# Cross-attention exponentials over three PSUM banks in place of two, value products in two column halves

### What does this kernel compute?

```python
scores = jnp.einsum('bhqd,bhkd->bhqk', Q, K) / jnp.sqrt(jnp.float32(D_K))
attn = jax.nn.softmax(scores, axis=-1)
out = jnp.einsum('bhqk,bhkd->bhqd', attn, V)
```

### What does the change do?

A unit is one head's bank of a step; there are 832. An exponential now takes three units in the order of the list, so there are 278. The six score banks become two triples. `pr` keeps 12 units. The value products of a step are issued in two halves of 256 query columns; after the scores of exponential x, TensorE issues halves until 3(x-2)//2 are done. A step counts in `s_pv` after its second half.

```diff
+            UNITS = 4 * GR * NB
+            EXPS = -(-UNITS // 3)
+            pr_at = pr[:].rearrange("p s j n -> p (s j) n")
+            def exp_of(step):
+                return (4 * step + 3) // 3
...
-                            act.wait_ge(s_sc, p + 1)
-                            if step >= 3:
-                                act.wait_ge(s_pv, step - 2)
-                            act.activation(pr[0:rows, step % 3, 2 * e:2 * e + 2, :], psum[0:rows, b:b + 2, :], ACT.Exp).then_inc(s_ex, 1)
...
+                def exponential(x):
+                    act.wait_ge(s_sc, x + 1)
+                    units = range(3 * x, min(3 * x + 3, UNITS))
+                    free = units[-1] // 4 - 2
+                    if free > 0:
+                        act.wait_ge(s_pv, free)
...
+                    act.activation(pr_at[0:rows, units[0] % 12:units[0] % 12 + len(units), :],
+                                   psum[0:rows, units[0] % 6:units[0] % 6 + len(units), :], ACT.Exp).then_inc(s_ex, 1)
...
+                def scores(x):
+                    if x > 1:
+                        pe.wait_ge(s_ex, x - 1)
+                    for u in range(3 * x, min(3 * x + 3, UNITS)):
+                        step, j = divmod(u, 4)
...
+                        for r in range(0, rows, 32):
+                            part = min(32, rows - r)
+                            mm = pe.matmul(psum[r:r + part, u % 6, :], k_op[0:SHIFT + 1, h, kt * P + r:kt * P + r + part],
+                                           q_op[0:SHIFT + 1, h, :], start=True, stop=True)
+                    mm.then_inc(s_sc, 1)
+
+                def weighted(half):
+                    step, part = divmod(half, 2)
...
+                    cols = slice(part * BLK // 2, (part + 1) * BLK // 2)
+                    if part == 0:
+                        pe.wait_ge(s_ex, min(exp_of(step), EXPS - 1) + 1)
+                        if kt == 0:
+                            pe.wait_ge(s_os, 4 * i + g)
                     for j in range(4):
+                        mm = pe.matmul(psum[32 * j:32 * j + 32, 6, cols], v_pad[0:rows, kt, 4 * g + j, :], pr_at[0:rows, (4 * step + j) % 12, cols],
+                                       start=kt == 0 and part == 0, stop=kt == KT - 1, skip_group_check=True)
+                    if part == 1:
+                        mm.then_inc(s_pv, 1)
...
+                def attention():
+                    halves = begun = 0
+                    for x in range(EXPS):
+                        scores(x)
+                        while halves < min(3 * (x - 2) // 2, 2 * GR * NB):
+                            weighted(halves)
+                            halves += 1
+                        while begun < GR * NB and exp_of(begun) <= x:
+                            beside(*divmod(begun, GR))
+                            begun += 1
+                    while halves < 2 * GR * NB:
+                        weighted(halves)
+                        halves += 1
```

More of the change, by code:

```diff
@@ L1277, in _ @@
                 sp.dma_start(y_rows[N:N + P], x2r[:, 1]).then_inc(s_zout, 16)
-                with sp.Fori(0, NB - 1) as i:
+                for i in range(NB - 1):
                     for g in range(4):
-                        sp.wait_ge(s_sc, 2 * GR * i + 2 * KT * (g + 1))
+                        sp.wait_ge(s_sc, exp_of(GR * i + KT * (g + 1) - 1) + 1)
                         load_query_parts(sp, i + 1, g)
@@ L1304, in next_w2 @@
                     load_w2(e, a, new)
-                sp.wait_ge(s_sc, 2 * GR * NB)
+                sp.wait_ge(s_sc, EXPS)
                 for a in range(2):
@@ L1404, in weights, with exponentials @@
                     act.activation(wx[:], wx[:], ACT.Exp).then_inc(s_exp, 1)
[L1406 to L1410, removed]
-                            act.wait_ge(s_sc, p + 1)
-                            if step >= 3:
-                                act.wait_ge(s_pv, step - 2)
[L1414 to L1417, removed]
-                            act.activation(pr[0:rows, step % 3, 2 * e:2 * e + 2, :], psum[0:rows, b:b + 2, :], ACT.Exp).then_inc(s_ex, 1)
-                        if n == 25 and not first:
+                def exponential(x):
[4 more added lines that the diff above has]
+                        act.wait_ge(s_pv, free)
+                    if x == 2:
+                        act.wait_ge(s_qp2, NB)
+                    rows = max(min(P, KEYS - u // 4 % KT * P) for u in units)
+                    act.activation(pr_at[0:rows, units[0] % 12:units[0] % 12 + len(units), :],
+                                   psum[0:rows, units[0] % 6:units[0] % 6 + len(units), :], ACT.Exp).then_inc(s_ex, 1)
+                def exponentials():
+                    done = 0
+                    for step in range(GR * NB):
+                        while done <= exp_of(step) and done < EXPS:
+                            exponential(done)
+                            done += 1
+                        i, n = divmod(step, GR)
+                        if n == 25 and i > 0:
                             deviations(i - 1)
-                        if n == 35 and not first:
+                        if n == 35 and i > 0:
                             weights(i - 1)
@@ L1432, in _ @@
                 act.wait_ge(s_shift, NB)
-                steps(0, True)
-                for i in range(1, NB):
-                    steps(i, False)
+                exponentials()
                 last_inverse()
@@ L1690, in _ @@
             def _(pe):
-                def scores(i, n):
+                def scores(x):
[3 more added lines that the diff above has]
+                        step, j = divmod(u, 4)
+                        i, n = divmod(step, GR)
+                        g, kt = divmod(n, KT)
+                        if kt == 0 and j == 0:
+                            if i == 0:
+                                keys_in(pe, g)
+                            pe.wait_ge(s_qop[g], 16 * (NPR + 1) * (i + 1))
+                        h = 4 * g + j
+                        rows = min(P, KEYS - kt * P)
+                        for r in range(0, rows, 32):
[3 more added lines that the diff above has]
+                    mm.then_inc(s_sc, 1)
@@ L1716, in weighted @@
                     for j in range(4):
-                        mm = pe.matmul(psum[32 * j:32 * j + 32, 6, :], v_pad[0:rows, kt, 4 * g + j, :], pr[0:rows, (GR * i + n) % 3, j, :],
-                                       start=kt == 0, stop=kt == KT - 1)
-                    mm.then_inc(s_pv, 1)
+                        mm = pe.matmul(psum[32 * j:32 * j + 32, 6, cols], v_pad[0:rows, kt, 4 * g + j, :], pr_at[0:rows, (4 * step + j) % 12, cols],
+                                       start=kt == 0 and part == 0, stop=kt == KT - 1, skip_group_check=True)
@@ L1777, in key_lengths, with beside @@
                     mm.then_inc(s_cps, 1)
[L1779 to L1788, removed]
-                            key_lengths()
[L1790 to L1804, removed]
+                def beside(i, n):
+                    if i == 0:
+                        if n == 5:
+                            key_lengths()
+                        return
+                    j = i - 1
+                    if n == 6:
+                        output(j, 0)
+                    elif n == 9:
+                        output(j, 1)
+                    elif n == 18:
+                        residual_turned(j, 0)
+                    elif n == 20:
+                        residual_turned(j, 1)
+                    elif n == 23:
+                        logits(j)
+                    elif n == 37:
+                        counts(j)
+                def attention():
[11 more added lines that the diff above has]
+                        halves += 1
                 prepare_tensor(pe)
@@ L1809, in _ @@
                 pe.wait_ge(v_set, 6)
[L1810 to L1813, removed]
+                attention()
                 last_output()
```

### Where does the old version spend its time?

How to read it: one execution, slowest core, us unless ns; L and a number is a source line. 1 busy time by engine, 2 the same in 40 slices (tenths; PEclk the granted TensorE clock), 3 DMA queues, 4 the chain that set the end, 5 groups by cost and what they waited for, 6 DMA issues and landing times.

```text
span 1326.3 us, 29857 instructions
## 1 busy us (share of the span) xinstructions
PE 1235.4 (93%) x10812; PEld 828.2 (62%) x10812; DVE 418.3 (32%) x840; ACT 670.4 (51%) x1218; POOL 373.9 (28%) x402
## 2 busy tenths in 40 slices
PE   7899999959999999999991899999999999999995
PEld 2456555423333333333331799999999999999994
DVE  2687786711322432343243111111111111111111
ACT  3432443449998999998970223333232333323231
POOL 1331340000000140140146334333343433334331
PEclk9999999979999999999995999999999999999998
DMA  6111111860000100100024564647323712526223
GB/s 234 42 34 50 36 39 27 148 147 19 21 14 29 42 14 30 40 16 7 28 107 181 198 196 133 204 127 275 76 36 95 232 33 40 160 61 203 36 36 80
DMA packets 51122, 116.84 MB, mean 88 GB/s; under 512 B 11521, under 2 KB 34641, under 8 KB 43713
## 3 DMA queue, kind: packets, MB, share of 16 engines
q1 hardware_dynamic: 32674, 90.73, 21.3%
q0 software_dynamic: 18368, 24.98, 9.7%
HBM read 203.98 MB, written 23.07 MB: 171 GB/s over the span
## 4 chain that ended last, share of the span: by engine, by line
PE 71%; ACT 2%; SPq 2%; issue 2%; DMA 2%; DVE 1%; POOL 1%; POOLq 0%; DVEq 0%; ACTq 0%
PE psum L1833 21%; PE psum L1841 20%; PE psum L1717 13%; PE psum L1706 12%; ACT pr L1418 2%; PE psum L1824 1%; POOL slot_rows L1348 1%; SPq L804 1%; PE psum L1731 1%; DMA shifts<-shift 1%; SPq L860 1%; PE psum L1760 0%; PE psum L1854 0%; SPq L871 0%; PE psum L1751 0%
## 5 line engine op out<-in xcount | busy, mean ns | idle before, releaser
L1418 ACT ACTIVATE pr<-psum 128x1024 f32<-128x1024 f32 (+1 forms) x416 | 383.3, 1074 | 43.1 <-PE psum L1706 43.1
L1446 ACT ACTIVATE q_room<-psum,arena 128x128 f32<-128x128 f32 x632 | 180.7, 368 | 422.1 <-PE psum L1833 422.1
L1833 PEld LDWEIGHTS psum<-q_room,arena 128*128 128x128 f32 x2528 | 294.5, 192 | 5.7 <-issue 0.9
L1833 PE MATMUL psum<-q_room,arena 128*128 128x128 f32 x2528 | 295.2, 275 | 1.2 <-DVE q_room L1662 1.2
L1841 PE MATMUL psum<-arena,q_room 128*128 128x256 f32 x1264 | 285.7, 379 | 0.0
L1841 PEld LDWEIGHTS psum<-arena,q_room 128*128 128x128 f32 x1264 | 234.1, 190 | 28.6
L1717 PE MATMUL psum<-pr,v_pad 128*32 128x512 f32 (+1 forms) x1664 | 223.0, 604 | 2.4 <-ACT pr L1418 1.8
L1706 PE MATMUL psum<-q_room,arena 97*32 97x512 bf16 (+1 forms) x3264 | 220.4, 380 | 0.9 <-DVE v_pad L993 0.6
L1368 POOL DMA_INDIRECT y_rows<-q_room,idx x79 | 125.6, 1590 | 301.1 <-DVE q_room L1671 262.0
L1706 PEld LDWEIGHTS psum<-q_room,arena 97*32 97x32 bf16 (+1 forms) x3264 | 95.7, 96 | 164.3 <-issue 119.7
L1669 DVE TENSOR_TENSOR yb<-psum,arena 128x256 f32<-128x256 f32 x79 | 33.5, 424 | 251.9 <-PE psum L1841 251.9
(11 more groups left out here) (226 smaller groups left out, 933.8 us busy)
## 6 DMA issues: line engine op xcount, KB each, us to landing
arena<-in_f_w_dram SPq DMA_DIRECT2D x81, 1028.0 KB
arena<-in_f_w_dram SPq DMA_DIRECT2D x81, 1024.0 KB
q_room<-q_parts SPq DMA_DIRECT2D x96, 64.0 KB
arena<-k_parts SPq DMA_DIRECT2D x24, 200.1 KB, 11.1
ekd<-ek SPq DMA_DIRECT2D x128, 32.0 KB, 2.0
q_parts<-outs SPq DMA_DIRECT2D x12, 256.0 KB, 9.9
k_parts<-kp SPq DMA_DIRECT2D x12, 208.0 KB, 2.3
y_rows<-ctx_t POOLq DMA_DIRECT2D x4, 512.0 KB, 3.6
```

Of the source, the lines that this page charges most:

```text
L1418: act.activation(pr[0:rows, step % 3, 2 * e:2 * e + 2, :], psum[0:rows, b:b + 2, :], ACT.Exp).then_inc(s_ex, 1)
L1446: act.activation(hid[:, a, f, :], psum[:, 2 * a + b, (f % 4) * P:(f % 4 + 1) * P], ACT.Gelu, bias=w1[:, a, KD * F + f:KD * F + f + 1]).the ...
L1833: mm = pe.matmul(psum[:, 2 * a + b, (f % 4) * P:(f % 4 + 1) * P], w1[:, a, k * F + f * P:k * F + (f + 1) * P], xgt[:, a, k, :], start=k == ...
```

### How fast was the old version?

| | |
|---|---|
| median of 3 runs | 1328.02 us (1326.54 to 1328.37) |
| profiled execution | 1328.11 us, span 1326.3 us |
| first and last exponential (L1418) start | 264.2 and 686.4 us |
| exponentials, 416 of two banks | 383.3 us busy, mean 1074 ns each |
| PE busy in 395 to 487 us, scores / value products | 49.73 / 50.32 us |
| products of the block before, on PE, in 391 to 487 us | L1731 4.0, L1760 2.0, L1751 1.3, L1768 and L1769 0.4 each |
| start of the router's exponential (L1404), once in each of blocks 1 to 3 | 451.2 first, 657.4 last |
| copy of bank 6 on VectorE (L1460), 16 of them | 692 ns each, from 308.3 to 688.7 us |

### Faster or slower?

The kernel now needs 3.8% more time.

| | before | after |
|---|---|---|
| median | 1327.3 us (1326.54 to 1328.37) | 1377.86 us (1374.4 to 1382.45) |
| ratio after to before | | 1.0382 (95% interval 1.0359 to 1.0405) |
| profiled execution, span | 1326.3 us | 1372.6 us |
| copies of bank 6 (L1460, now L1470), first to last start | 308.3 to 688.7 us | 311.5 to 733.7 us |

The change makes the kernel 50.6 us slower. The profiled execution is the fastest of the four timed ones (1374.4 us). Of the 46.3 us that its span grew, 45.0 lie between the start and the last copy of bank 6 (733.7 less 688.7), so nearly the whole loss lies there; the first copy comes 3.2 us later and the other 41.8 come between the copies, in the attention stage. The granted clock from 311 to 680 us was 1.00 in both profiles, so the clock does not explain the difference.

A forecast was written before the change was run, and what follows sets the result against it. The prediction took a loop of waits between ScalarE and TensorE to bind at 2.0 us a step against 1.83: plus 35 to 40 us, less 7 hidden, plus 2 of bank 6 waits, near +30, so 1358 us, range 1336 to 1372.

The forecast's parts named there:

- The rates: ScalarE bounds the undisturbed steps at 1.83 us; exponentials of 1536 columns, about 1.29 us each, take 1.72 a step.
- The loop: In the attention steps, scores of x wait for exponential x-2, and exponential x for value products mostly issued after those scores.
- the size of the loop: Four exponentials, or three steps, take 6.1 us, 2.0 a step against 1.83: 35 to 40 us over 195 steps.
- The hidden products: The room that the loop leaves on TensorE hides perhaps 7 us of the products beside the steps.
- The ends of the groups: Waits for the copy of bank 6 give back about 2 us.
- The first group: The loop's cost was summed over the 195 steps after the first group only.
- strongest case for a faster kernel: Answers quicker or overlapping, loop doesn't bind; steps at TensorE's rate, 0.08 us shorter, less 5 us: 1317 us; faster: 0.12.

### Why the forecast went the right way and fell short

The main cause of the 50.6 us (1377.86 us after against 1327.3 before, ratio 1.0382) is the wait of exponentials for space in `pr`. The space comes free with value products that TensorE issues behind the scores of the same exponential, and those scores wait for the exponential two earlier. So ScalarE and TensorE take turns in a loop that took 6.24 us for three steps (a step is one tile of 128 keys for four heads; 208 in all). With room in `pr` for 15 units in place of 12 (a unit is one head's part of a step), and nothing else changed, the kernel took 1328.17 us, 1.0002 of the kernel before.

- **The rates.** The forecast said that ScalarE sets the pace before, at 1.83 us a step, and that wider exponentials would save ScalarE time, to 1.72 a step. The direction holds, the size doesn't: with the wait removed the exponentials of 1536 columns follow each other 1.33 us apart and a step takes 1.79 us. The column had been priced at 0.73 ns from two unlike kinds, exponentials of 1024 columns and activations of 128.
- **The loop.** The forecast expected the two engines to wait for each other in a loop, and named its parts: the exponential, the scores, one half or a pair of halves (a half is a step's value products for 256 of the 512 query columns), back to the exponential. The chain of waits after shows these pieces in this order, with the wait for `s_pv`, the count of steps whose value products are done, in it. With the value products ahead of the scores and nothing else changed the kernel took 1348.6 us, so 29 of the 50.6 us came back by the order alone. With value products undivided it took 1397.85 us, and the loop grew from 6.24 to 6.66 us.
- **The step that failed: the size of the loop.** The forecast put the loop at 6.1 us for three steps, "2.0 a step", and at 35 to 40 us over the 195 steps after the first 13. It measured 6.24 us, 2.08 a step. A group of 13 steps (the time from one copy of bank 6 to the next) took 23.73 us in block 0 before, 1.825 a step, so 195 x (2.08 - 1.825) is 50 us. The chain after shows where: TensorE answered 0.04 us after an exponential's end and not 0.07; but from the start of the scores to the next exponential it was 0.83 + 0.49 + 0.08 = 1.40 us with one half (1.33 forecast) and 0.83 + 0.92 + 0.08 = 1.83 with a pair (1.77 forecast). The forecast's parts add up to 6.14, or 42 us over 195 steps; it then shortened 6.14 to 6.1 and 6.1 / 3 to 2.0, and a hundredth of a microsecond in the step is 2 us here.
- **The hidden products.** The forecast let the idle time of TensorE hide 7 us of the products of the block before. By the times of the groups it hid more. The four groups of block 1 took 103.1 us before, 8.1 over four undisturbed groups of 23.73; after, they took 114.2, only 4.3 over four of 27.47, the mean of block 0. That is 3.8 in block 1; the same count gives 4.8 in block 2 and 5.7 in block 3, where the last group takes only 24.82 us. Together it is 14 us.
- **The ends of the groups.** The forecast had 2 us for the waits for the copy of bank 6, which must be read out before the next group's value products overwrite it. TensorE's idle time before value products, ended by that copy, is 6.0 us. A pair of halves can straddle the end of a group with no scores in between. A group of 13 steps takes 27.2 to 27.9 us in block 0, 2.11 a step and not 2.08, which is 6 us over 195 steps.
- **The first group.** It was left out of the sum. Its copy starts 3.2 us later (311.5 against 308.3), and as late with room for 15 units (311.8), so it is late without the wait for space too. Value products are now issued further behind their exponentials, but the granted clock also differs there (0.77 before, 0.68 after, from 264 to 290 us); which of them it is was not tried.

Together these give the growth up to the last copy of bank 6: 50 + 6 - 14 + 3 = 45 us. The loop was 10 to 15 us larger than forecast, and that twice as much was given back, 14 us and not 7, made up for about half of this by chance.

The forecast's strongest case for a faster kernel was that the loop doesn't bind and steps fall to TensorE's 1.74 to 1.76, for 1317 us. With room for 15 units, so without the loop, the kernel came to 1328.17, not 1317: what ScalarE saves a step (1.825 to 1.79 is 7 us over 195) is given back. The copies of bank 6 span 376.5 us there against 380.4, 3.9 less, and begin 3.5 later. In block 0 nothing is left of the saving: three groups take 71.15 us there (311.83 to 382.98) against 71.18 before. Part of it goes at the ends of the groups: around the copy at 311.83 us two exponentials start 2.48 us apart (311.52 and 314.00) in place of 1.33. Which part of the new order costs how much of the whole was not tried.

The repeated gap on TensorE before the scores, 0.55 us at 348.59 in the kernel after, went when `pr` got three more units of SBUF, with the same PSUM. Perfetto Trace Analysis of the Trainium skill, section Optimization Strategy, says that the same gap repeating on an engine that should be saturated can mean too little SBUF or PSUM for the next tile. The trace agrees: four turns of TensorE took 6.24 us with the gap and 5.37 without it.

### What carries over to other kernels?

When buffers are regrouped, write down for each wait which earlier instruction releases it and where that stands in the releasing engine's order. If it stands behind the work that feeds the waiting instruction, the two engines can end up taking turns, and a saving in one's rate can be lost: here wider exponentials cost 50.6 us until the wait was gone. Add up the pieces of that loop from the trace, divide by the steps it spans without rounding, and compare it with the busiest engine's time per step; here 6.24 / 3 = 2.08 us against the 1.79 a step with the loop gone, where ScalarE's exponentials followed each other without a gap.

### What did the runs show of the hardware that was not expected?

- A column of a wide exponential cost more than estimated: exponentials of 1024 columns ran 0.917 us apart before, those of 1536 run 1.33 apart with room for 15 units, and (1.33 - 0.917) / 512 is 0.81 ns a column, not 0.73. ScalarE: Activation LUTs of the Trainium skill, section Step-by-step: what each stage is for, gives 0.833 ns for an element of any function; the trace comes close to that with its 0.81.
- Halving the columns cost TensorE little: a half took 0.43 to 0.44 us and a pair 0.86 to 0.87 where TensorE was not held up, as its pieces with room for 15 units show in the chain of waits (L1723 makes scores, L1738 value products):

```profile
345.65 0.65 PE psum L1723 x12
346.30 0.43 PE psum L1738 x8
346.73 0.74 PE psum L1723 x12
347.47 0.87 PE psum L1738 x16
```

With value products undivided, those of a step took 0.86 us as well, from their start to that of the next scores (428.86 to 429.72):

```profile
428.86 1.03 PE L1729 MATMUL psum<-pr,v_pad 128*32 128x512 f32 x8
429.72 0.82 PE L1716 MATMUL psum<-q_room,arena 97*32 97x512 bf16 x12
```
